# First layer norm: gain and shift rows loaded broadcast from memory instead of spread by TensorE, and fourteen warm-up products in a row

## Chip, cores and metric

The kernel runs on all 8 cores of one Trainium2 chip, each on its own 16 of the 128 graphs, 1,024 tokens. No core talks to another. The metric is the device time in microseconds of the slowest core, the median of repeated runs.

## What is computed

One transformer layer over graphs of 64 nodes with 512 features, in fp32:

```python
nx = _layernorm(x, ln1_g, ln1_b)          # (x - mu) * rsqrt(var + eps) * g + b
q = (nx @ Wq + bq).reshape(B, S, HEADS, HEAD_DIM)
k = (nx @ Wk + bk).reshape(B, S, HEADS, HEAD_DIM)
v = (nx @ Wv + bv).reshape(B, S, HEADS, HEAD_DIM)
scores = jnp.einsum('bqhd,bkhd->bhqk', q, k) / np.sqrt(HEAD_DIM)
scores = jnp.where(adj_mask[:, None, :, :], scores, NEG)
attn = jax.nn.softmax(scores, axis=-1)
out = jnp.einsum('bhqk,bkhd->bqhd', attn, v).reshape(B, S, H) @ Wo + bo
x = x + out
nx = _layernorm(x, ln2_g, ln2_b)
mlp = jax.nn.gelu(nx @ W1 + b1, approximate=False) @ W2 + b2
return x + mlp
```

## The kernel before

A core holds its 1,024 tokens as eight row groups of 128 tokens (`rows`, slots n = 0 to 7), four to a tile of 512. Every large product is made of three products of rounded halves: each weight chunk and each activation is cut into a high part (`cut_hi`, on ScalarE) and a remainder (`cut_lo`, on GpSimd, for two chunks on VectorE). There is no scheduler: each engine runs the list written out in its block, in that order, and semaphores between the lists set the pace.

This change concerns only the beginning, up to the first products with Wv. What each engine's list holds there:

- **SyncE** (from L282) issues loads into one queue, in order: row groups x0 and x1 (`load_x`, L269), the four 256 KB chunks of Wv (`load_wv`, L272), x2 and x3, the four chunks of Wq and of Wk (L281), the bias columns (L293), x4 to x7, and then rows that are needed later, among them broadcast loads: `bv_row` (L296), `bo_row` (L299), `g_row` (L300) and `b_row` (L301), each of which reads one 2 KB row of memory into all 128 partitions, between them the adjacency mask (L297) and Wo (L298).
- **ScalarE** issues two small loads of its own at the start, 2 KB each (L491, L492): the first layer norm's gain and shift, into partitions 0 and 32 of `ln1_rows`. Then it cuts the high parts of Wv's chunks 0, 1 and 2 as they land (L427), takes the first transposed row group out of PSUM (`out_zT(0)`, L437), cuts chunk 3, and goes on with `out_zT(1)`.
- **GpSimd** sets the identity matrix, a column of -0.5 and a square of ones (L334 to L338), then computes 1/sqrt(var + eps) of row group 0 (`norm_power`, L344), cuts the remainder of Wv's chunk 0 (L350), computes that of row group 1, and cuts chunks 1 and 2.
- **TensorE** waits for the constants, makes four warm-up products of the identity with itself (`warm_up`, L968), then `spread_ln1` (L962): two products of one row of ones with one row of `ln1_rows`, which put the gain and the shift into all 128 partitions of PSUM banks `ps_g` and `ps_b` (the two halves of `ps_o`). Three more warm-up products follow, then `turn(0)`, the four transposes of the normalised row group 0 (L868), two more warm-up products, and the four value units `first_v` (L854), each 12 products of 512 columns, with the transposes of the next row group after the sixth product.
- **VectorE** first takes the moments of row group 0 (L595, L600, L602) and the statistics of row group 1, then `centre(0)` (L614: subtract the mean, multiply by the gain out of `ps_g`), `normalise(0)` (L624: multiply by 1/sqrt, add the shift out of `ps_b`), the moments of row group 1, `centre(1)`, `normalise(1)`, the remainder of the transposed row group 0 (`lo_zT`, L630), the remainder of Wv's chunk 3 (L635), and then `row_stats(2)` and the same steps for row groups 2 and 3, with `lo_zT` of the group before in the middle.

After the value units TensorE goes through 8 units with Wq and Wk on this tile, the second tile, attention and the MLP, almost without a pause. `centre` and `normalise` read the gain and shift from PSUM for the eight row groups of the first layer norm, and from the SBUF rows `g_row` and `b_row` for the second.

Of the kernel before, what the change touches and what calls it, by code (L numbers as in the profile page):

```python
# [26 lines left out]
P = 128  # L27
GRAPHS, NODES, DIM, FF, HEADS = 128 // NCORES, 64, 512, 2048, 8
DH = DIM // HEADS
KC = DIM // P  # L30
# [6 lines left out]
SUBS = TILES * SL  # L37
# [4 lines left out]
QK_DONE = [ORDER[i].index(UNITS - 1) + 1 for i in range(TILES)]  # L42
HIDDEN0 = TILES * UNITS
STASH = 8
WARM_UP = (4, 3, 2)
RING = 8
EPS = 1e-5
NEG = -1.0e9
# [6 lines left out]
def build_program():  # L55
# [26 lines left out]
    with ctx:  # L82
# [26 lines left out]
        def at(name, slot, shape, dt=FP32):  # L109
            return nc.alloc_sbuf_tensor_at(name, shape, dt, offset=base + slot * CHUNK)  # L110
# [22 lines left out]
        probsT = at("probsT", 87, [P, HP, P])  # L133
        mask = at("mask", 88, [P, GRAPHS, NODES])
        z_next = at("z_next", 98, [P, SL, DIM])
        ln1_rows = at("ln1_rows", 92, [64, DIM])
        ones = at("ones", 93, [P, P])
        oT_hi, oT_lo = at("oT_hi", 90, [P, HP, P], F32R), at("oT_lo", 91, [P, HP, P], F32R)


# [10 lines left out]
        def bank(name, shape):  # L151
# [8 lines left out]
        ps_zT_other = ps_x1[:, :].rearrange("p (c t) -> p c t", c=KC)  # L160
        ps_acc = [ps_s[:, :, :, :].rearrange("p a b c -> p (a b c)"), ps_pT[:, :, :].rearrange("p a b -> p (a b)"),
                  ps_o[0][:, :], ps_o[1][:, :]]
        ps_g, ps_b = ps_o


        consts_set = sem("consts_set")
        ln1_loaded = [sem("ln1_g_loaded"), sem("ln1_b_loaded")]
        ln1_spread = sem("ln1_spread")
        ln2_loaded = [sem("ln2_g_loaded"), sem("ln2_b_loaded")]
        bv_loaded = sem("bv_loaded")  # L170
        bo_loaded = sem("bo_loaded")
# [94 lines left out]
        @block.sync  # L266
        def _(sp):
            def load_x(n):
                sp.dma_start(rows[:, n, :], x_v[n, :, :]).then_inc(x_loaded[n], 16)  # L269

            def load_wv(c):
                sp.dma_start(wv[2][:, c, :], chunked(Wv)[:, c, :]).then_inc(wv_loaded[c], 16)  # L272

            def load_w1(g):
                sp.dma_start(w1[g][2][:, :, :], w1_v[g, :, :, :]).then_inc(w1_loaded[g], 16)

            def load_w2(c):
                sp.dma_start(w2[c][2][:, :], w2_v[c, :, :]).then_inc(w2_loaded[c], 16)

            def load_square(parts, w, sems, c):  # L280
                sp.dma_start(parts[2][:, c, :], chunked(w)[:, c, :]).then_inc(sems[c], 16)  # L281

            load_x(0)
            load_x(1)
            for c in range(KC):
                load_wv(c)
            for n in range(2, SL):
                load_x(n)
            for c in range(KC):
                load_square(wq, Wq, wq_loaded, c)  # L290
            for c in range(KC):
                load_square(wk, Wk, wk_loaded, c)
            sp.dma_start(cols_sb[:, :], cols).then_inc(cols_loaded, 16)  # L293
            for n in range(SL, SUBS):
                load_x(n)
            sp.dma_start(bv_row[:, :], row(bv)).then_inc(bv_loaded, 16)  # L296
            sp.dma_start(adj_b[:, :, :], adj).then_inc(adj_loaded, 16)  # L297
            sp.dma_start(wo[2][:, :, :], chunked(Wo)).then_inc(wo_loaded, 16)  # L298
            sp.dma_start(bo_row[:, :], row(bo)).then_inc(bo_loaded, 16)  # L299
            sp.dma_start(g_row[:, :], row(ln2_g)).then_inc(ln2_loaded[0], 16)  # L300
            sp.dma_start(b_row[:, :], row(ln2_b)).then_inc(ln2_loaded[1], 16)  # L301
            load_w2(0)
            load_w2(1)

            sp.wait_ge(unit_done, UNITS + ORDER[1].index(K0 - 1) + 1)
            load_w1(0)
            sp.wait_ge(unit_done, UNITS + QK_DONE[1])
            load_w1(1)
            sp.wait_ge(unit_done, TILES * UNITS)
            load_w1(2)  # L310
            load_w1(3)

            sp.wait_ge(v_ready, SUBS)
            sp.dma_start(b2_row[:, :], row(b2)).then_inc(b2_loaded, 16)

            sp.wait_ge(s_done, SUBS)
            for c in range(2, 6):
                load_w2(c)
            sp.wait_ge(pv_done, SUBS)
            for c in range(6, 8):  # L320
                load_w2(c)
            sp.wait_ge(masked, SUBS)
            sp.wait_ge(o_done, SUBS)
            for c in range(8, FC):
                load_w2(c)
            for n in range(SUBS):
                sp.wait_ge(out_ready, n + 1)
                sp.dma_start(out_v[n, :, :], rows[:, n, :]).then_inc(out_stored, 16)
            sp.wait_ge(out_stored, 16 * SUBS)
# [3 lines left out]
        def _(pool):  # L333
            pool.memset(ident[:, :], 0.0).then_inc(consts_set, 1)  # L334
            pool.memset(neg_half[:, :], -0.5).then_inc(consts_set, 1)
            pool.memset(ones[:, :], 1.0).then_inc(consts_set, 1)
            pool.wait_ge(consts_set, 3)
            pool.affine_select(out=ident[:, :], in_=ident[:, :], compare_op=ALU.not_equal, fill=1.0, base=0,  # L338
                               pattern=[[-1, P]], channel_multiplier=1).then_inc(consts_set, 1)

# [81 lines left out]
        def _(act):  # L422
# [65 lines left out]
                   .then_inc(h_ready, 1)  # L488


            act.dma_start(ln1_rows[0:1, :], ln1_g.rearrange("(a n) -> a n", a=1)).then_inc(ln1_loaded[0], 16)  # L491
            act.dma_start(ln1_rows[32:33, :], ln1_b.rearrange("(a n) -> a n", a=1)).then_inc(ln1_loaded[1], 16)  # L492
            act.wait_ge(consts_set, 2)
            act.activation(table_probe[:, :], neg_half[:, :], ACT.Copy)
            for c in range(KC - 1):
# [92 lines left out]
        def _(dve):  # L588
# [15 lines left out]
            def centre(m):  # L604

                dve.wait_ge(moments_ready, m + 1)
                if m == 0:
                    dve.wait_ge(ln1_spread, 1)
                if m == SUBS:
                    dve.wait_ge(ln2_loaded[0], 16)  # L610
                if 2 <= m < SL or m >= SUBS:
                    dve.wait_ge(zT_done, m - 1)
                g = ps_g if m < SUBS else g_row
                dve.scalar_tensor_tensor(out=normed(m), in0=rows[:, m % SUBS, :], scalar=moments[:, m, 0:1],  # L614
                                         in1=g[:, :], op0=ALU.subtract, op1=ALU.mult).then_inc(centred, 1)

            def normalise(m):

                if m == SUBS:
                    dve.wait_ge(ln2_loaded[1], 16)  # L620
                dve.wait_ge(centred, m + 1)
                dve.wait_ge(rstd_ready, m + 1)
                b = ps_b if m < SUBS else b_row
                dve.scalar_tensor_tensor(out=normed(m), in0=normed(m), scalar=rstd[:, m, 0:1],  # L624
                                         in1=b[:, :], op0=ALU.mult, op1=ALU.add).then_inc(z_ready, 1)

# [71 lines left out]
                dve.tensor_tensor(rows[:, n, :], ps_acc[n % SL], rows[:, n, :], ALU.add).then_inc(out_ready, 1)  # L698


            dve.wait_ge(consts_set, 4)
            row_stats(0)
            mean_and_variance(0)
            row_stats(1)
# [92 lines left out]
        def _(pe):  # L797
# [156 lines left out]
                if c < FC - 1 and SL - 1 in subs:  # L954
                    ins.then_inc(mlp_done, 1)

            def spread_ln1():

                for r, ps in ((0, ps_g), (1, ps_b)):
                    pe.wait_ge(ln1_loaded[r], 16)  # L960
                    at_row = slice(32 * r, 32 * r + 1)
                    ins = pe.matmul(ps[:, :], ones[at_row, :], ln1_rows[at_row, :], start=True, stop=True)  # L962
                ins.then_inc(ln1_spread, 1)

            def warm_up(products):

                for _ in range(products):
                    pe.matmul(ps_unit[0][:, 0:P], ident[:, :], ident[:, :], start=True, stop=True)  # L968


            pe.wait_ge(consts_set, 4)
            warm_up(WARM_UP[0])
            spread_ln1()
            warm_up(WARM_UP[1])
            turn(0)
            warm_up(WARM_UP[2])
            for t, turn_next_at in enumerate((6, 6, 6, None)):
                first_v(t, turn_next_at)
            for u in range(Q0, K0):
# [80 lines left out]
```

## Times and profile before

| what | us |
|---|---|
| median of 3 runs (311.12 to 311.38) | 311.32 |
| time of the profiled execution | 310.26 |
| its span, from the first to the last instruction, on its slowest core (5) | 308.7 |
| spans of all cores | 306.7 to 308.7 |
| TensorE matmul busy on core 5 | 299.6 (97%) |
| VectorE, GpSimd, ScalarE busy | 145.7, 106.6, 93.0 |

The span is 1.56 us shorter than the execution's own time (310.26), and that execution was 1.06 us shorter than the median of the runs. All times inside the trace count from the first instruction of the core that is named. An idle time in square brackets is that of the engine just before the instruction, with what ended it. TensorE runs at one of two clock levels, 1.2 or 2.4 GHz; the column of the granted clock shows 1.00 in every stretch of the first 30 us, so the level is read from the pace of the products.

### The profile page before, as it was taken

What the parts mean: (1) busy time and instruction counts of PE and PEld (TensorE: products, weight loads), DVE (VectorE), ACT (ScalarE), POOL (GpSimd) and SP (SyncE); (2) the same over time, 40 slices, a digit from 0 to 9 for tenths busy, and PEclk for the clock granted to TensorE, in tenths of its full rate; (3) what the DMA queues carried; (4) which work ended last, traced back from release to release, by engine and by line L of the source; (5) the groups of instructions that cost most, each with busy time, mean ns of one, the idle gap of its engine ahead of it and who ended that gap; (6) DMA issues with size and microseconds to landing.
All of it is one profiled execution on the core that took longest, in us unless ns stands there. A gap on an engine that the chain in (4) does not pass through costs nothing.

```text
span 308.7 us, 5062 instructions; the slowest of 8 cores (306.7 to 308.7 us)
## 1 busy us (share of the span) xinstructions
PE 299.6 (97%) x1782; PEld 243.2 (79%) x1782; DVE 145.7 (47%) x244; ACT 93.0 (30%) x163; POOL 106.6 (35%) x94
## 2 busy tenths in 40 slices
PE   7999999999999999999999999999999999999993
PEld 4777888878886787777888888888888888888882
DVE  3867712467665646663697425453522212121123
ACT  2355254233335246555931131210010010101100
POOL 1618785961101736696399124500000000000000
PEclk9999999999999999999999999999999999999999
DMA  6999600000500590052550000000210000000003
GB/s 170 310 273 182 107 1 2 0 2 2 137 2 0 105 315 28 2 128 63 131 159 0 0 2 1 0 1 2 86 51 2 0 0 0 2 0 0 2 0 138
DMA packets 10014, 18.57 MB, mean 60 GB/s; under 512 B 1026, under 2 KB 1154, under 8 KB 9988
## 3 DMA queue, kind: packets, MB, share of 16 engines
q1 hardware_dynamic: 9984, 18.23, 22.4%
q8 instruction: 15, 0.25, 0.3%
q14 instruction: 11, 0.09, 0.1%
q10 hardware_dynamic: 4, 0.00, 0.0%
HBM read 16.14 MB, written 2.10 MB: 59 GB/s over the span
## 4 chain that ended last, share of the span: by engine, by line
PE 92%; DMA 2%; issue 2%; POOL 1%; SPq 1%; ACT 1%; DVE 0%; ACTq 0%; DVEq 0%; POOLq 0%
PE ps_unit L800 16%; PE ps_unit L802 15%; PE ps_unit L801 15%; PE ps_o L802 5%; PE ps_o L800 5%; PE ps_o L801 5%; PE ps_x L800 3%; PE ps_s L882 3%; PE ps_unit L854 3%; PE ps_x L802 2%; PE ps_x L801 2%; PE ps_s L802 2%; PE ps_s L801 2%; PE ps_s L800 2%; PE ps_pT L800 2%; PE ps_pT L802 2%
## 5 line engine op out<-in xcount | busy, mean ns | idle before, releaser
L689 DVE CAST h_hi<-h 128x512 fp32r<-128x512 f32 x32 | 16.4, 514 | 86.1 <-PE ps_o L802 86.0
L350 POOL TENSOR_TENSOR w_lo<-w_raw,w_hi 128x512 fp32r<-128x512 f32 x32 | 43.3, 1375 | 27.9 <-ACT w_hi L427 27.9
L800 PE MATMUL ps_unit<-yT_lo,w_hi 128*128 128x512 f32 x128 | 50.5, 394 | 0.1
L801 PE MATMUL ps_unit<-yT_hi,w_hi 128*128 128x512 f32 x128 | 49.9, 390 | 0.0
L802 PE MATMUL ps_unit<-yT_hi,w_lo 128*128 128x512 f32 x128 | 49.9, 390 | 0.0
L487 ACT ACTIVATE h<-ps_unit,cols_sb 128x512 f32<-128x512 f32 x24 | 16.5, 687 | 110.3 <-PE ps_unit L802 105.6
L344 POOL TENSOR_TENSOR rstd<-var_eps,neg_half 128x1 f32<-128x1 f32 x16 | 11.4, 716 | 51.1 <-DVE var_eps L602 51.0
L800 PEld LDWEIGHTS ps_unit<-yT_lo,w_hi 128*128 128x128 f32 x128 | 24.0, 188 | 5.3 <-issue 0.2
L802 PEld LDWEIGHTS ps_unit<-yT_hi,w_lo 128*128 128x128 f32 x128 | 24.0, 188 | 5.1
L801 PEld LDWEIGHTS ps_unit<-yT_hi,w_hi 128*128 128x128 f32 x128 | 24.0, 188 | 4.9
L691 DVE TENSOR_TENSOR h_lo<-h,h_hi 128x512 fp32r<-128x512 f32 x32 | 24.9, 777 | 3.3
L800 PE MATMUL ps_o<-w_lo,h_hi 128*128 128x512 f32 x64 | 24.9, 390 | 0.0
L802 PE MATMUL ps_o<-w_hi,h_lo 128*128 128x512 f32 x64 | 24.9, 389 | 0.0
L801 PE MATMUL ps_o<-w_hi,h_hi 128*128 128x512 f32 x64 | 24.9, 389 | 0.0
L427 ACT ACTIVATE w_hi<-w_raw 128x512 fp32r<-128x512 f32 x32 | 18.7, 621 | 0.0
L800 PEld LDWEIGHTS ps_o<-w_lo,h_hi 128*128 128x128 f32 x64 | 12.0, 188 | 2.5
L802 PEld LDWEIGHTS ps_o<-w_hi,h_lo 128*128 128x128 f32 x64 | 12.0, 188 | 2.5
L801 PEld LDWEIGHTS ps_o<-w_hi,h_hi 128*128 128x128 f32 x64 | 12.0, 188 | 2.5
L800 PE MATMUL ps_x<-wo_lo,oT_hi 128*128 128x512 f32 x32 | 13.0, 408 | 1.0 <-DVE oT_lo L667 0.9
L800 PE MATMUL ps_unit<-zT_lo,wk_hi 128*128 128x512 f32 x32 | 13.3, 415 | 0.0
L800 PE MATMUL ps_unit<-zT_lo,wq_hi 128*128 128x512 f32 x32 | 12.9, 403 | 0.3 <-POOL wq_lo L350 0.3
L595 DVE BATCH_NORM_STATS2 stats<-rows 128x6 f32<-128x512 f32 x16 | 11.0, 690 | 4.2 <-DMA rows<-x 3.8
(118 smaller groups left out, 573.1 us busy)
## 6 DMA issues: line engine op xcount, KB each, us to landing
w_raw<-W SPq DMA_DIRECT2D x16, 256.0 KB, 5.0
w_raw<-W SPq DMA_DIRECT2D x4, 1024.0 KB, 7.1
rows<-x SPq DMA_DIRECT2D x8, 256.0 KB, 8.3
out<-rows SPq DMA_DIRECT2D x8, 256.0 KB, 2.3
wv_raw<-Wv SPq DMA_DIRECT2D x4, 256.0 KB, 6.0
wq_raw<-Wq SPq DMA_DIRECT2D x4, 256.0 KB, 7.6
wk_raw<-Wk SPq DMA_DIRECT2D x4, 256.0 KB, 8.4
wo_raw<-Wo SPq DMA_DIRECT2D x1, 1024.0 KB, 15.3
```

Of the source, the lines that this page charges most:

```text
L344: pool.tensor_tensor(rstd[:, m, :], var_eps[:, m, :], neg_half[:, :], ALU.pow).then_inc(rstd_ready, 1)
L350: pool.tensor_tensor(lo, raw, hi.bitcast(FP32), ALU.subtract).then_inc(w_ready_pool, 1)
L427: act.activation(hi, raw, ACT.Copy).then_inc(w_hi_ready, 1)
L487: act.activation(h[:, q % RING, :], ps_unit[q % 2][:, :], ACT.Gelu, bias=b1_col[:, q % FC:q % FC + 1])\
L595: dve.bn_stats(stats[:, m, :], rows[:, m % SUBS, :]).then_inc(stats_ready, 1)
L689: dve.tensor_copy(h_hi[:, q % 2, :], h[:, q % RING, :]).then_inc(h_hi_ready, 1)
L691: dve.tensor_tensor(h_lo[:, q % 2, :], h[:, q % RING, :], h_hi[:, q % 2, :].bitcast(FP32), ALU.subtract)\
L800: pe.matmul(ps, lhs_hi, rhs_lo, start=start, stop=False)
L801: pe.matmul(ps, lhs_hi, rhs_hi, start=False, stop=False)
L802: return pe.matmul(ps, lhs_lo, rhs_hi, start=False, stop=stop)
L854: ins = pe.matmul(ps_unit[t % 2][:, :], (zT_hi, zT_lo)[lhs][0][:, c, own], wv[rhs][:, c, :], start=k == 0, stop=k == len(products) - 1)
L882: ins = pe.matmul(ps_s[part, hp, g, :], qT[i][part, hp, tokens], kT[i][part, hp, tokens], start=True, stop=True)
```

## The change

The two small loads of ScalarE, the rows they filled, the square of ones and the spreading by TensorE are gone. In their place SyncE loads gain and shift broadcast, 256 KB each in SBUF, into `ln1_g_row` and `ln1_b_row`: the gain behind x1, the shift behind Wv's chunk 0. `centre(0)` now waits for the gain's load and `normalise(0)` for the shift's; all eight row groups read the SBUF rows. TensorE makes fourteen warm-up products ahead of `turn(0)` and three behind it (before: four, three and two). VectorE no longer waits for the constants at its start.

```diff
-WARM_UP = (4, 3, 2)
+WARM_UP = (14, 3)
...
-        ln1_rows = at("ln1_rows", 92, [64, DIM])
-        ones = at("ones", 93, [P, P])
+        ln1_g_row, ln1_b_row = at("ln1_g_row", 92, [P, DIM]), at("ln1_b_row", 93, [P, DIM])
...
             load_x(0)
             load_x(1)
-            for c in range(KC):
+            sp.dma_start(ln1_g_row[:, :], row(ln1_g)).then_inc(ln1_loaded[0], 16)
+            load_wv(0)
+            sp.dma_start(ln1_b_row[:, :], row(ln1_b)).then_inc(ln1_loaded[1], 16)
+            for c in range(1, KC):
                 load_wv(c)
...
-            pool.memset(ones[:, :], 1.0).then_inc(consts_set, 1)
-            pool.wait_ge(consts_set, 3)
+            pool.wait_ge(consts_set, 2)
...
-            act.dma_start(ln1_rows[0:1, :], ln1_g.rearrange("(a n) -> a n", a=1)).then_inc(ln1_loaded[0], 16)
-            act.dma_start(ln1_rows[32:33, :], ln1_b.rearrange("(a n) -> a n", a=1)).then_inc(ln1_loaded[1], 16)
...
                 if m == 0:
-                    dve.wait_ge(ln1_spread, 1)
+                    dve.wait_ge(ln1_loaded[0], 16)
...
-                g = ps_g if m < SUBS else g_row
+                g = ln1_g_row if m < SUBS else g_row
...
             def normalise(m):
 
+                if m == 0:
+                    dve.wait_ge(ln1_loaded[1], 16)
...
-                b = ps_b if m < SUBS else b_row
+                b = ln1_b_row if m < SUBS else b_row
...
-            dve.wait_ge(consts_set, 4)
             row_stats(0)
...
-            pe.wait_ge(consts_set, 4)
+            pe.wait_ge(consts_set, 3)
             warm_up(WARM_UP[0])
-            spread_ln1()
+            turn(0)
             warm_up(WARM_UP[1])
-            turn(0)
-            warm_up(WARM_UP[2])
```

How the loads stand in SyncE's queue before, from its first:

```order
L266 UNCONDITIONAL_BRANCH
L269 DMA rows<-x 128x512 x2
L272 DMA wv_raw<-Wv 128x512 x4
L269 DMA rows<-x 128x512 x2
L281 DMA wq_raw<-Wq 128x512 x4
L281 DMA wk_raw<-Wk 128x512 x4
```

Two row groups and then the whole of Wv come first. The same queue with the change (`ln_g_row` and `ln_b_row` are the two broadcast rows of 256 KB):

```order
L263 UNCONDITIONAL_BRANCH
L266 DMA rows<-x 128x512 x2
L282 DMA ln_g_row<-ln_g 128x512
L269 DMA wv_raw<-Wv 128x512
L284 DMA ln_b_row<-ln_b 128x512
L269 DMA wv_raw<-Wv 128x512 x3
L266 DMA rows<-x 128x512 x2
```

The gain is now third and the shift fifth; Wv's chunk 0 has moved from third to fourth place, and its chunks 1 to 3 and everything behind them by two places. TensorE's list before, from its first instruction to the first value unit (`ps_zT` takes the transposes of `turn(0)`):

```order
L796 UNCONDITIONAL_BRANCH
L968 MATMUL ps_unit<-ident 128x128 x4
L962 MATMUL ps_o<-ln_rows,ones 128x512 x2
L968 MATMUL ps_unit<-ident 128x128 x3
L868 MATMUL ps_zT<-ident,z 128x128 x4
L968 MATMUL ps_unit<-ident 128x128 x2
L854 MATMUL ps_unit<-wv_hi,zT_hi 128x512 x4
```

The spreading stood between the first two groups of warm-up products. The same list with the change:

```order
L794 UNCONDITIONAL_BRANCH
L958 MATMUL ps_unit<-ident 128x128 x14
L866 MATMUL ps_zT<-ident,z 128x128 x4
L958 MATMUL ps_unit<-ident 128x128 x3
L852 MATMUL ps_unit<-wv_hi,zT_hi 128x512 x4
```

The two spreading products are gone, seven more warm-up products stand ahead of the transposes and one more behind them; what follows is unchanged.

## Rows read from the trace of the kernel before

**Rows 1.** The chain that ended last, core 5: start us, us, what.

```profile
3.35 5.94 DMA wv_raw<-Wv
...
9.60 0.58 ACT zT_hi L437
```

**Rows 2.** Timeline of TensorE, core 5: start us, us, instruction and count, idle before it.

```profile
2.07 2.05 PE L968 MATMUL ps_unit<-ident 128*128 128x128 f32 x8 [2.07 <-POOL ident L338]
...
10.42 2.04 PE L854 MATMUL ps_unit<-wv_hi,zT_hi 128*128 128x512 f32 x4 [0.41 <-ACT zT_hi L437]
...
14.56 1.07 PE L854 MATMUL ps_unit<-wv_lo,zT_hi 128*128 128x512 f32 x4
...
20.23 0.63 PE L868 MATMUL ps_x<-ident,z 128*128 128x128 f32 x4
```

**Rows 3.** The same for core 1.

```profile
10.10 1.17 PE L854 MATMUL ps_unit<-wv_hi,zT_hi 128*128 128x512 f32 x4 [0.20 <-ACT zT_hi L437]
...
18.90 0.63 PE L868 MATMUL ps_x<-ident,z 128*128 128x128 f32 x4
```

**Rows 4.** Span and mean granted clock of two cores.

```profile
core 1: 307.1 us, clock 0.999
...
core 5: 308.7 us, clock 0.998
```

**Rows 5.** Timeline of VectorE, core 5.

```profile
6.25 0.75 DVE L614 SCALAR_TENSOR_TENSOR z<-rows,moments,ps_o 128x512 f32<-128x512 f32 x1 [0.54 <-PE ps_o L962]
7.17 0.75 DVE L624 SCALAR_TENSOR_TENSOR z<-z,rstd,ps_o 128x512 f32<-128x512 f32 x1 [0.17 <-DVE z L614]
...
8.22 0.75 DVE L614 SCALAR_TENSOR_TENSOR z<-rows,moments,ps_o 128x512 f32<-128x512 f32 x1
9.54 0.75 DVE L624 SCALAR_TENSOR_TENSOR z<-z,rstd,ps_o 128x512 f32<-128x512 f32 x1 [0.57 <-POOL rstd L344]
...
12.39 0.68 DVE L595 BATCH_NORM_STATS2 stats<-rows 128x6 f32<-128x512 f32 x1
```

**Rows 6.** Load of x1, the second in the queue: issue start, time to landing.

```profile
L269 SPq DMA_DIRECT2D rows<-x x1: 415/415/415, 1.5 to 1.5; - x1
...
DMA to landing us min/median/max: 3.0/3.0/3.0
```

**Rows 7.** Load of Wv's chunk 2, the fifth in the queue.

```profile
L272 SPq DMA_DIRECT2D wv_raw<-Wv x1: 429/429/429, 2.9 to 2.9; - x1
...
DMA to landing us min/median/max: 6.0/6.0/6.0
```

**Rows 8.** Load of x3, the eighth in the queue.

```profile
L269 SPq DMA_DIRECT2D rows<-x x1: 439/439/439, 4.3 to 4.3; - x1
...
DMA to landing us min/median/max: 7.3/7.3/7.3
```

**Rows 9.** Later loads, first 30 us: issue line, KB, us to landing.

```profile
wo_raw<-Wo SPq DMA_DIRECT2D x1, 1024.0 KB, 15.3
...
b_row<-ln_b SPq DMA_DIRECT2D x1, 256.0 KB, 18.9
```

**Rows 10.** Timeline of SyncE's queue: when these two were issued.

```profile
14.23 0.63 SPq L298 DMA_DIRECT2D wo_raw<-Wo  x1
...
17.12 0.69 SPq L301 DMA_DIRECT2D b_row<-ln_b  x1
```

**Rows 11.** Three stretches of core 5: engines' busy us, granted clock, DMA share, GB/s.

```profile
5.00:6.00 1.00, 1.00 (x4) 0.00 (x0) 0.71 (x2) 0.00 (x0) 0.55 (x1) 1.00 0.29 102
30.20:33.30 3.10, 3.10 (x15) 2.56 (x14) 2.29 (x5) 0.69 (x1) 3.10 (x3) 1.00 0.95 79
16.00:17.00 1.00, 1.00 (x7) 0.79 (x6) 0.92 (x2) 0.33 (x1) 0.00 (x0) 1.00 0.91 313
```

**Rows 12.** `centre` on VectorE and the remainders cut on GpSimd: ns min/median/max, first and last start.

```profile
L614 DVE SCALAR_TENSOR_TENSOR z<-rows,moments,g_row x8: 745/752/1787, 72.1 to 187.3; 128x512 f32<-128x512 f32 x8
...
L614 DVE SCALAR_TENSOR_TENSOR z_next<-rows,moments,ps_o x4: 747/748/748, 26.4 to 36.1; 128x512 f32<-128x512 f32 x4
```

```profile
L350 POOL TENSOR_TENSOR wk_lo<-wk_raw,wk_hi x4: 1290/1292/1297, 27.1 to 32.4; 128x512 fp32r<-128x512 f32 x4
```

More of the change, by code:

```diff
@@ L162, in build_program @@
                   ps_o[0][:, :], ps_o[1][:, :]]
-        ps_g, ps_b = ps_o
         consts_set = sem("consts_set")
         ln1_loaded = [sem("ln1_g_loaded"), sem("ln1_b_loaded")]
-        ln1_spread = sem("ln1_spread")
         ln2_loaded = [sem("ln2_g_loaded"), sem("ln2_b_loaded")]
@@ L955, in down @@
                     ins.then_inc(mlp_done, 1)
[L957 to L963, printed above, removed]
             def warm_up(products):
```

## The prediction

> **What bounds the kernel now.** I read the chain that ended last first. After its first microseconds it is almost all TensorE, so what the beginning loses or gains reaches the end in full; the question is when TensorE gets into its stride. At the beginning the chain is not TensorE's: it runs through the load of Wv, which ends at 9.3 (3.35 + 5.94), then ScalarE's copy of the first transposed row group at 9.60 [rows 1], and only at 10.42 the first value product [rows 2]. Second, TensorE's own timeline, for its pace. On core 5 the first four value products take 2.04 us, the four from 14.56 on 1.07 [rows 2]: about 0.5 against 0.23 us for 512 columns, the lower and the upper of the two clock levels. TensorE had worked with short gaps since 2.07 and stayed at the lower level. On core 1 the very first four take 1.17 [rows 3], so this core was at the upper level at once. From the first value product to the last transposes of the stage core 5 needs 20.23 - 10.42 = 9.81 us, core 1 18.90 - 10.10 = 8.80. Third, the spans: core 5 is the slowest, 1.6 us behind core 1 [rows 4]. A late rise of the clock thus costs the slowest core about 1.0 us, and that is what this change can win. Fourth, VectorE's timeline [rows 5]: `centre(0)` at 6.25, after 0.54 us of waiting for the spreading; `normalise(0)` at 7.17; then without much rest to `row_stats(2)` at 12.39. Fifth, the loads.
>
> **When the rows arrive.** This is the largest term. `normalise(0)` starts at 7.17 today and will need the shift's row, now fifth in the queue. Today's fifth load is issued at 2.9 and lands 6.0 us later, at 8.9 [rows 7]. That is the lower bound if a broadcast row costs what any 256 KB load costs there: between x1 (1.5 + 3.0 = 4.5) [rows 6] and x3 (4.3 + 7.3 = 11.6) [rows 8] six loads land, one per 1.2 us. But a broadcast row is no ordinary load in this trace. Wo lands at 14.2 + 15.3 = 29.5 and `b_row` at 17.1 + 18.9 = 36.0 [rows 9, 10]; in these 6.5 us three broadcast rows land, 2.2 us each. In the stretch of `g_row` alone the DMA engines are 95% busy and move 79 GB/s, against 313 in a stretch of weights [rows 11]: 256 KB take all of its 3.1 us. So the extra over an ordinary load of the beginning is 0 to 1.9 us for each row, and I take 2.2 - 1.2 = 1.0, because that rate, like the start, is of loads that run into each other. Two rows then put the shift at 8.9 + 2.0 = 10.9 (ends 8.9 and 12.7), and `normalise(0)` **3.7 us later**. The gain, third, comes earlier than that and sets nothing.
>
> Wv moves too. Its chunk 2 becomes seventh: between today's fifth (8.9) and eighth (11.6), some 10.7, plus 2.0 for the rows, about 12.7 where it was 8.9. ScalarE cuts it before it copies the transposed row group, so the first value product comes about as late as through the rows, 3.7 us. Chunk 3 becomes eighth, 13.6 plus one ScalarE pass of about 0.6 (that of zT_hi is 0.58 [rows 1]), 14.2; VectorE needs it shortly before `row_stats(2)`. The three delays run side by side, so one of them counts. x2, x3 and Wq slip by about as much as their users do. The rows and weights behind them have the whole of the Wq and Wk units as cover; if that cover went, `b_row` would be next, and the second layer norm needs it tens of microseconds later (first `centre` from it at 72.1 [rows 12]).
>
> **What is given back on VectorE.** `normalise(1)` waits 0.57 us for GpSimd's 1/sqrt at 9.54. Without that wait it would start at 8.22 + 0.75 + 0.17 = 9.14 [rows 5]. GpSimd has cut chunk 0 by then in the new order, so **-0.4**.
>
> **What the SBUF rows cost.** `centre` and `normalise` read the rows from SBUF instead of PSUM. Taken alone that is free: 752 ns in the middle against 748 [rows 12]. But the slowest `centre` that reads `g_row` took 1,787 ns, while those that read PSUM never took more than 748, even while GpSimd cut four chunks of Wk (1.29 us each, between 27.1 and 33.7) [rows 12]. So an operation with both operands in SBUF can stand behind a GpSimd cut, and now all sixteen of the first layer norm can. On the path are those of groups 0 to 3. GpSimd cuts Wv's chunk 0 around `normalise(0)` and chunk 1 just when `normalise(1)` may start, since both wait for the same 1/sqrt. Bounds: 0, and twice 1.0. I take one collision, **+1.0** (1.79 - 0.75). Groups 4 to 7 collide with the cuts of Wk, but their transposes come only after the first Wk unit, so this hides. The Trainium skill (SBUF — State Buffer, "Who interferes with whom") has the rule: a VectorE instruction with two SBUF inputs and a GpSimd instruction that reads SBUF exclude each other, and the second one is fully blocked. The trace agrees (1,787 against 748 ns). By it both `normalise` steps would be held, and the sum below would be about 1 us longer.
>
> **What the warm-up wins.** Fourteen products in a row start at 2.07; eight halves take 2.05 us at the lower level [rows 2], so fourteen products are at most 28/8 x 2.05 = 7.2 us and end by 9.3, earlier if the clock rises in between. They end before `turn(0)` can start (10.9 + 0.75 = 11.7), so they delay nothing. If the clock rises in them and stays, the slowest core gains what separates it from core 1: 9.81 - 8.80, **-1.0**. Bounds: 0 and -1.6, the whole difference of the spans [rows 4].
>
> **At nothing:** the removed spreading (its only waiter, `centre(0)`, is no longer the last thing waited for), the three products behind `turn(0)` (they run while ScalarE copies), the memset of ones, ScalarE's two small loads, and VectorE's wait for the constants; all of them lie ahead of 7.17, where `normalise(0)` now waits for the row anyway.
>
> **The sum** for core 5: 3.7 - 0.4 + 1.0 - 1.0 = **+3.3 us**. The profiled execution took 310.26, which gives 313.6; it was 1.06 us below the median of the runs, which I carry over: 311.32 + 3.3 = **314.6**.
>
> **The rivals.**
> - *The clock falls again.* Between the end of the warm-up (9.3 or earlier) and `turn(0)` (11.7) TensorE has nothing to do for 2.4 us or more. No row of this trace shows it idle for so long once it has worked. If it comes back at the lower level, the 1.0 is not won: +4.3, 315.6. The Trainium skill (TensorE: Matmul & The Clock Gate, "What's actually happening") calls the lower level the default, which activity lifts and idleness restores; no run here has shown the fall. Chance 0.15.
> - *A broadcast row costs what any load costs.* For it: the beginning is slow anyway (102 GB/s between 5 and 6 us [rows 11]), so the rows may fill idle engines. The shift lands at 8.9: 1.7 - 0.4 + 1.0 - 1.0 = +1.3, 312.6. Chance 0.20.
> - *Each takes the 3.1 us of `g_row` in full.* The shift lands at 12.7: +5.1, 316.4. Chance 0.07.
> - *Faster: the rows come in the gap.* Between 5 and 6 us the engines are busy for 0.29 of the time [rows 11]. If both rows land in such gaps and push nothing, the shift is there by 7.2, no collision falls on the path and only the clock counts: -1.0, 310.3. It decides at a delay of 1.4 us (0.4 given back, 1.0 by the clock): a shift that lands before 8.6, or before 7.6 if one collision remains. Against it: today's fifth load is no earlier than 8.9. Chance 0.09.
> - *No difference that shows:* delay and clock cancel, 311.3. Chance 0.04.
>
> **How the numbers follow.** The forecast keeps 0.45. A measurement here can tell about 0.2%, 0.6 us, from no change. Faster is the fourth rival alone, 0.10 rounded up; no change is the last one and the lower part of the second, 0.08; slower is the rest, 0.82. The range from 311.3 to 316.6 leaves out the fourth rival and the case of full-price rows with the clock lost on top, and holds the others with the bounds of the collisions.
>
> **What would show it.** In the new profile: the shift's load landing near 10.9, `normalise(0)` waiting for it; one `normalise` or `centre` of the first two groups near 1.8 us; `row_stats(2)` on VectorE about 4.3 us later than 12.39; the first four value products in 1.2 us on every core; the spans of the cores closer together. Wrong it would be if the shift landed before 8.6, or if the first value product came at 11 or earlier.

## The result and the profile after

The changed kernel takes **316.61 us** in the median of 4 runs (316.42 to 317.16) against 311.35 (311.12 to 311.48) of the kernel before on the same chip: ratio **1.0173**, 95% interval 1.0155 to 1.019. It is slower by 5.3 us. Forecast were 314.6 and a range from 311.3 to 316.6, whose upper end it just passes. The profiled execution took 316.72. Times and ratios here and below are of executions in the chip's usual, faster state.

The spans come first, three cores of the eight:

```profile
core 2: 315.2 us, clock 0.984
core 3: 309.8 us, clock 0.994
...
core 5: 311.6 us, clock 0.995
```

Core 5, the slowest before and the one the sum was made for, lost 2.9 us [rows 4]; core 3 lost 2.5 (307.3 before), and core 2, now the slowest, 6.8 (308.4 before). The spans have moved apart, from 2.0 us between fastest and slowest core to 5.4. In three of the four runs core 2 takes 314.9 to 315.2 us and core 3 309.8 to 311.5; in the fourth it is the other way round, 311.0 and 315.6.

The chain that ended last, core 2 (start us, us, what):

```profile
2.90 11.37 DMA ln_b_row<-ln_b
14.50 1.20 DVE z L623
15.83 1.09 PE ps_zT L866 x4
16.92 1.28 PE ps_unit L958 x6
18.20 2.67 PE ps_unit L852 x6
```

Where the load of Wv stood before [rows 1], the shift's row stands now: 11.37 us from issue to landing, where the load in the same fifth place took 6.0 [rows 7]. `normalise(0)` follows it at once, then the transposes. On six of the eight cores the chain begins with this row; on core 0 it goes through a load of Wv (9.93 us), on core 4 through one of x (8.91).

TensorE on core 2 (start us, us, instruction and count, idle before it), against [rows 2]:

```profile
1.94 6.24 PE L958 MATMUL ps_unit<-ident 128*128 128x128 f32 x28 [1.94 <-POOL ident L337]
15.83 1.09 PE L866 MATMUL ps_zT<-ident,z 128*128 128x128 f32 x4 [7.65 <-DVE z L623]
...
17.87 2.04 PE L852 MATMUL ps_unit<-wv_hi,zT_hi 128*128 128x512 f32 x4
...
27.73 0.63 PE L866 MATMUL ps_x<-ident,z 128*128 128x128 f32 x4
...
32.29 0.39 PE L798 MATMUL ps_unit<-zT_lo,wq_hi 128*128 128x512 f32 x1
```

The warm-up is over at 8.18, then TensorE idles for 7.65 us, and the first four value products take 2.04 us again: the lower clock level. (The warm-up's 28 halves took 6.24 us here and 5.07 on core 5, where 28 at the lower level would take 7.2; so the clock had risen in it.) The last row is the first product with Wq. From it to the end of the span every core takes 282.8 to 283.9 us here and 282.9 to 284.0 in the kernel before, so all that the change costs lies ahead of it.

VectorE on core 2 and then on core 5, against [rows 5]:

```profile
9.77 0.75 DVE L611 SCALAR_TENSOR_TENSOR z<-rows,moments,ln_g_row 128x512 f32<-128x512 f32 x1 [3.71 <-DMA ln_g_row<-ln_g]
14.50 1.19 DVE L623 SCALAR_TENSOR_TENSOR z<-z,rstd,ln_b_row 128x512 f32<-128x512 f32 x1 [3.98 <-DMA ln_b_row<-ln_b]
...
17.25 1.69 DVE L623 SCALAR_TENSOR_TENSOR z<-z,rstd,ln_b_row 128x512 f32<-128x512 f32 x1 [0.51 <-POOL rstd L343]
...
20.54 0.68 DVE L592 BATCH_NORM_STATS2 stats<-rows 128x6 f32<-128x512 f32 x1
```

```profile
10.45 1.81 DVE L623 SCALAR_TENSOR_TENSOR z<-z,rstd,ln_b_row 128x512 f32<-128x512 f32 x1 [3.11 <-DMA ln_b_row<-ln_b]
...
13.83 1.68 DVE L623 SCALAR_TENSOR_TENSOR z<-z,rstd,ln_b_row 128x512 f32<-128x512 f32 x1 [0.51 <-POOL rstd L343]
...
17.13 0.68 DVE L592 BATCH_NORM_STATS2 stats<-rows 128x6 f32<-128x512 f32 x1
```

On both cores VectorE waits twice for a row and then, as before, for 1/sqrt; the second `normalise` takes 1.7 us and not 0.75. All eight cores, from their timelines (us from the start of the span):

| core | shift row landed | `normalise(0)` | first value product | first Wq product, before | first Wq product, after |
|---|---|---|---|---|---|
| 0 | 12.39 | 12.62 | 15.55 | 24.05 | 29.75 |
| 1 | 12.68 | 12.91 | 15.84 | 23.48 | 30.15 |
| 2 | 14.27 | 14.50 | 17.87 | 25.41 | 32.29 |
| 3 | 9.40 | 9.63 | 12.72 | 24.41 | 26.96 |
| 4 | 13.53 | 13.76 | 16.75 | 24.54 | 30.89 |
| 5 | 10.22 | 10.45 | 14.44 | 24.79 | 28.67 |
| 6 | 12.21 | 12.45 | 15.38 | 25.17 | 29.67 |
| 7 | 11.79 | 12.02 | 15.21 | 23.65 | 29.40 |

`normalise(0)` started at 7.2 before, on core 7 at 7.4. It is 5.1 us later in the mean (12.29), and the first Wq product 5.3 (29.72 against 24.44): the delay is all there when `normalise(0)` starts, and what comes behind adds 0.2.

What the loads do meanwhile, on core 2 (stretch, busy us of PE, PEld, DVE, ACT and POOL, granted clock, DMA share, GB/s), against [rows 11]:

```profile
7.00:8.00 1.00, 1.00 (x6) 0.96 (x5) 0.00 (x0) 0.00 (x0) 0.00 (x0) 1.00 0.75 70
...
10.00:11.00 1.00, 0.00 (x0) 0.00 (x0) 0.52 (x1) 0.00 (x0) 0.00 (x0) 1.00 0.78 100
11.00:12.00 1.00, 0.00 (x0) 0.00 (x0) 0.00 (x0) 0.00 (x0) 0.00 (x0) 0.69 0.85 90
12.00:13.00 1.00, 0.00 (x0) 0.00 (x0) 0.00 (x0) 0.00 (x0) 0.00 (x0) 0.50 0.82 184
```

In the stretches at 7, 10 and 11 us the DMA engines are busy for three quarters of the time and more and move 70 to 100 GB/s, about what they moved with `g_row` alone, 79. From 8 to 10 us, left out here, they move 131 and 199. The granted clock falls from 1.00 to 0.50 in the pause, between 11 and 12 us.

### The profile page after: what moved, and what is told of

Same layout as the page of the kernel before. It is cut to its first block, busy times and chain, and to the rows that moved or that the text cites. A ratio compares the mean times of both kernels' runs of the same rounds, so it can differ in the third digit from the quotient of the medians.

```text
span 315.2 us, 5083 instructions; the slowest of 8 cores (309.8 to 315.2 us)
## 1 busy us (share of the span) xinstructions
PE 300.1 (95%) x1794; PEld 245.8 (78%) x1794; DVE 151.0 (48%) x244; ACT 93.2 (30%) x163; POOL 110.8 (35%) x93
## 4 chain that ended last, share of the span: by engine, by line
PE 90%; DMA 4%; issue 2%; DVE 2%; POOL 1%; SPq 1%; ACT 0%; DVEq 0%; ACTq 0%; POOLq 0%
PE ps_unit L798 15%; PE ps_unit L800 14%; PE ps_unit L799 14%; PE ps_o L798 5%; PE ps_o L800 5%; PE ps_o L799 5%; DMA ln_b_row<-ln_b 4%; PE ps_x L798 3%; PE ps_s L880 3%; PE ps_unit L852 3%; PE ps_x L800 2%; PE ps_x L799 2%; PE ps_s L798 2%; PE ps_pT L798 2%; PE ps_s L800 2%; PE ps_s L799 2%
## 5 line engine op out<-in xcount | busy, mean ns | idle before, releaser
L343 POOL TENSOR_TENSOR rstd<-var_eps,neg_half 128x1 f32<-128x1 f32 x16 | 14.5, 906 | 52.4 <-DVE var_eps L599 52.3
```

The costliest lines, as they stand in the source:

```text
L343: pool.tensor_tensor(rstd[:, m, :], var_eps[:, m, :], neg_half[:, :], ALU.pow).then_inc(rstd_ready, 1)
```

## The experiments

Thirteen kernels ran. "Row late" is the landing of the shift's row on its latest core; "first Wq" the start of the first Wq product, on the latest core and in the mean, from the profiled execution.

| what was run | time, us | ratio to before (95%) | row late | first Wq, latest / mean |
|---|---|---|---|---|
| the change | 316.61 | 1.0173 (1.0155 to 1.019) | 14.27 | 32.29 / 29.72 |
| e1, rows from 128 copies | 313.8 | 1.0076 (1.0048 to 1.0104) | 9.85 | 28.23 / 27.75 |
| e9, four copies, four transfers | 313.87 | 1.0089 (1.0069 to 1.0109) | 10.58 | 29.62 / 28.30 |
| e11, one row, four transfers | 315.01 | 1.0112 (1.0091 to 1.0133) | 12.46 | 30.04 / 29.11 |
| e12, four copies, one transfer, in blocks | 319.36 | 1.0278 (1.0259 to 1.0297) | no landing record | 35.90 / 32.78 |
| e13, four copies, one transfer, interleaved | 315.26 | 1.0068 (1.0043 to 1.0093) | 9.56 | 28.10 / 27.26 |
| e10, rows ahead of x0 | 317.88 | 1.0218 (1.0193 to 1.0242) | 8.78 | 33.48 / 30.43 |
| e7, before + two broadcast loads | 317.43 | 1.0176 (1.015 to 1.0202) | unused | 32.99 / 29.46 |
| e8, before + two ordinary loads | 313.4 | 1.0063 (1.0042 to 1.0084) | unused | 27.96 / 27.54 |
| e2, warm-up into the pause | 316.35 | 1.0167 (1.0136 to 1.0199) | 14.42 | 31.85 / 29.57 |
| e3, before, longer warm-up | 310.42 | 0.997 (0.995 to 0.999) | none | 27.68 / 24.71 |
| e4, before, rows copied to SBUF | 314.31 | 1.0093 (1.0065 to 1.0121) | none | 26.80 / 26.16 |
| e5, e1 with the rows in PSUM | 312.93 | 1.0054 (1.0031 to 1.0076) | 10.49 | 28.33 / 27.04 |
| e6, GpSimd's cut held back | 316.04 | 1.0148 (1.012 to 1.0177) | 14.80 | 31.58 / 29.40 |

The kernel before took 311.2 to 311.5 us in all of these series, but 310.47 beside e12 and 313.32 beside e13; the ratios compare within a series. Beside e13 the granted clock of cores 0 to 3 was lower in the kernel before as well (0.98 to 0.99), so for e13 the landing of the row and the first Wq product count for more than the ratio.

### Is it the row that is dear, or the place?

**e1**: the change, but each row is read from an input that holds it 128 times.

```diff
-            sp.dma_start(ln1_g_row[:, :], row(ln1_g)).then_inc(ln1_loaded[0], 16)
+            sp.dma_start(ln1_g_row[:, :], ln1_g_t).then_inc(ln1_loaded[0], 16)
```

(the shift's row likewise; the copies are made with the inputs)

> The changed kernel, but gain and shift come from 128 x 512 inputs that already hold 128 copies of the row (copies made with the inputs), so that each partition reads its own 2 KB of memory; place in the queue and volume stay. Theory (128 readers of one 2 KB row are what makes the load slow): the shift lands on every core at 8.5 to 10 us instead of 9.4 to 14.3, normalise(0) starts at 9 to 10, median 312.5 to 313.5. Rival (two more loads of 256 KB ahead of Wv are the cost, whatever they read): the shift lands as in the changed kernel, median 316 to 317.

The shift landed at 9.07 to 9.85 on all cores, and the time is 3.0 us less than the change's (1.0173 less 1.0076, of 311.4); 313.8 us is a little above what was expected. The windows of core 2 show what a row from 128 copies does to the loads:

```profile
7.00:8.00 1.00, 0.36 (x4) 0.17 (x2) 0.07 (x1) 0.00 (x0) 0.00 (x0) 1.00 0.93 293
...
11.00:12.00 1.00, 0.72 (x4) 0.75 (x5) 0.89 (x4) 0.80 (x2) 0.37 (x1) 0.50 1.15 365
```

293 and 365 GB/s where the change moves 70 and 90. Place, volume and form of the transfer are those of the change; the same bytes read from one row by 128 partitions thus cost 3.0 us of time. The rest, 2.4 us, stays with ordinary loads and with rows that lie in SBUF (e5, below).

**e9, e11, e12, e13** take apart what about the one row is dear: the number of partitions that read it, or the form of the transfer.

```diff
+            for j in range(4):
+                sp.dma_start(ln1_g_row[32 * j:32 * j + 32, :], ln1_g_c[j:j + 1, :].to_broadcast([32, DIM])).then_inc(ln1_loaded[0], 16)
```

e9 is this (`ln1_g_c` holds the row four times, the waits go to 64); e11 has the same loop with the one row as the source of all four; e12 and e13 have one transfer again, from a source of shape [4, 32, 512] that repeats within a copy, and of [32, 4, 512], where partition p reads copy p mod 4.

> The changed kernel, but each row is held four times in memory and loaded by four transfers, each of one copy into 32 partitions; volume and place in the queue stay. Theory (readers of one 2 KB row hold each other up, so fewer readers for each copy cost less): from x1's landing to the shift's, summed over the two cores that share a memory, 9.5 to 12 us instead of 14.5 to 15 in the changed kernel and 9.3 to 10.3 with 128 copies; median 313.5 to 315.5. Rival (reading any row more than once costs the whole price): sums above 13.5, median 316 to 317.

> The control for the run with four copies: each row again in four transfers of 32 partitions, but all four read the one row. Theory A (what costs is that 128 partitions read the same 2 KB): the rows land as late as in the change, the shift at 12 to 14 us on the later core of each pair, and the time is that of the change, ratio 1.016 to 1.020 (316.4 to 317.6 us). Theory B (one transfer of 256 KB from a single row is spread badly, and four smaller transfers are spread well): the shift lands at 9.5 to 10.6 us on all cores and the time is that of the four copies, ratio 1.007 to 1.011 (313.5 to 314.8 us).

> The fourth corner: four copies of each row in memory, but one transfer of 128 partitions for each row, 32 partitions to a copy. So far: one transfer from one row 316.6 us, four transfers from one row 315.0, four transfers from four copies 313.9, one transfer from 128 copies 313.8. Theory A (the number of partitions that read the same 2 KB sets the price, and splitting helps only because it spreads these reads out): the shift lands by 10.6 us on all cores, ratio 1.007 to 1.010 (313.6 to 314.6 us). Theory B (splitting is what helps, and the copies matter less): the shift lands at 11.3 us or later on the later core of each pair, ratio 1.011 to 1.018 (314.8 to 317.0 us).

> The fourth corner again, with the source read in another order: four copies of each row, one transfer of 128 partitions, partition p reading copy p mod 4, so that the outermost dimension of the source is 32 and not 4. In the run before, with 32 neighbouring partitions to a copy, the outermost dimension was 4 and normalise(0) started at 13.8 to 18.7 us. Theory A (the number of partitions that read the same 2 KB sets the price): normalise(0) starts by 10.8 us on all cores, ratio 1.007 to 1.010 (313.5 to 314.6 us), and the run before was slow only by the way in which its outermost dimension spread it. Theory B (splitting is what helps): normalise(0) starts at 11.5 us or later on the later core of each pair, ratio 1.011 to 1.018 (314.8 to 317.0 us). If it is as slow as the run before (ratio over 1.02), the form of the source costs by itself and neither theory is tested.

e9 came out as the reading by few partitions would have it. e11 met neither theory in full: its ratio lies at the upper end of theory B, but the shift lands at up to 12.46. Four transfers from the one row win back more than half of what e1 does (0.0061 of 0.0097). e12 met neither either, and was far worse. e13 then gave about the ratio of e1, with the shift at 8.3 to 9.6 on all cores. The two `normalise(0)` of core 3, e12 first, then e13:

```profile
18.73 0.75 DVE L627 SCALAR_TENSOR_TENSOR z<-z,rstd,ln_b_row 128x512 f32<-128x512 f32 x1 [8.91 <-DMA ln_b_row<-ln_b_c]
```

```profile
9.42 1.84 DVE L627 SCALAR_TENSOR_TENSOR z<-z,rstd,ln_b_row 128x512 f32<-128x512 f32 x1 [1.51 <-DMA ln_b_row<-ln_b_c]
```

Same copies, same bytes, one transfer each: only the order of the source's dimensions differs, and it is worth 9 us at this place. The Trainium skill (DMA: Bandwidth & Descriptors, "Why a DMA increments its semaphore by 16 and not by 1") says how: the slowest dimension of an access pattern sets how many of the 16 engines a transfer uses, and an outermost dimension of 4 leaves it 4. The trace agrees in direction; how many engines moved e12's rows it does not show. With that set apart, e13 against the change says that four copies in one transfer are enough, though its source also has one dimension more. That the one row is dear when 128 partitions read it in one transfer is shown by e1 against the change, where nothing else differs. The number of readers is not the whole of it: in e11 all 128 partitions still read the one row, and between e11 and e9, which differ in the copies alone, there is only 0.0023, with intervals that overlap. Why splitting helps so much is not shown.

**e10**: both rows ahead of x0, in the first two places of the queue.

> The changed kernel with gain and shift as the very first loads, ahead of x0 and x1, so that their price shows with nothing ahead of them. Theory (each row costs about 3 us by itself wherever it stands): the gain lands 3 us or more after the first packets, near 5.5, the shift near 8 to 9, x0 and x1 behind it, median 315 to 318. Rival (the price comes of mixing with the loads around it): the shift lands by 6, median 312 to 314.

It is slower still, and the shift lands at 6.9 to 8.8, where the second load of the kernel before, x1, lands at about 4.5 [rows 6]: (8.8 - 4.5) / 2 = up to 2.1 us more for a row even in the first places. What comes behind slips: x0 landed at 7.6 to 10.7, x1 at 8.3 to 11.4.

### Is it the wait for the rows, or what they push back?

**e7** and **e8** leave the kernel before as it is, with the rows spread by TensorE, and only add two loads that nothing reads, in the places of the change's rows: from the one row (e7), and from 128 copies (e8). ScalarE waits for both after the value units.

```diff
-            for c in range(KC):
+            sp.dma_start(extra_g[:, :], row(ln1_g)).then_inc(extra_loaded[0], 16)
+            load_wv(0)
+            sp.dma_start(extra_b[:, :], row(ln1_b)).then_inc(extra_loaded[1], 16)
+            for c in range(1, KC):
```

> The kernel before with nothing changed but two more loads in SyncE's queue, at the places that gain and shift have in the changed kernel: the same broadcast rows, into SBUF that nothing reads; the layer norm's rows are still spread by TensorE. Theory (the broadcast loads delay Wv as much as they delay the layer norm, either alone would cost most of the time): Wv's chunk 2 lands at 12 to 16 us, the first value product comes at 14 to 17, median 314 to 316. Rival (only VectorE's wait for the rows matters): below 312.

> The same with two ordinary loads (128 copies of the row in memory) in place of the broadcast ones. Theory: Wv's chunks land 1.2 to 2.4 us later, the median is 0.8 to 1.8 above the kernel before, 312.0 to 313.0. Rival (slack in ScalarE's and VectorE's order hides them): 311.2 to 311.6.

e7 costs as much as the whole change, with `normalise(0)` on time. ScalarE and VectorE on its slowest core, core 0:

```profile
12.33 0.63 ACT L432 ACTIVATE wv_hi<-wv_raw 128x512 fp32r<-128x512 f32 x1 [8.95 <-DMA wv_raw<-Wv]
15.38 0.63 ACT L432 ACTIVATE wv_hi<-wv_raw 128x512 fp32r<-128x512 f32 x1 [2.41 <-DMA wv_raw<-Wv]
```

```profile
7.18 0.75 DVE L631 SCALAR_TENSOR_TENSOR z<-z,rstd,ps_o 128x512 f32<-128x512 f32 x1 [0.17 <-DVE z L621]
```

So Wv alone, pushed back by the loads, gives the loss, and the wait for the shift beside it costs nothing more: delays side by side, as the prediction had it. Both e7 and e8 cost more than was expected of them. e8 puts the price of two ordinary loads in these places at about 2.0 us (1.0063); e7 against e8 puts that of reading one row at 3.5 (1.0176 less 1.0063, of 311.4).

### What is the clock worth?

**e2** is the change with 36 warm-up products in place of 14, which reach into the pause; **e3** the kernel before with `WARM_UP = (4, 4, 4)`.

```diff
-WARM_UP = (14, 3)
+WARM_UP = (36, 3)
```

> The changed kernel with 36 warm-up products ahead of turn(0) instead of 14, so that TensorE works until about 13 us while the shift is on its way. Theory A (the clock's fall in the pause costs what a late rise cost before): granted clock 1.00 from its rise on, first four value products in 1.2 us on all cores, median 315.6 (1.0 less than the changed kernel). Theory B (VectorE's chain sets the pace of the value stage, a slow TensorE hides behind it): the same clock, but at most 0.4 us less, 316.2 to 316.6.

> The kernel before with 4, 4 and 4 warm-up products instead of 4, 3 and 2, which fill the pauses ahead of turn(0) and ahead of the first value product; rows still spread by TensorE. If a fuller beginning lifts the clock ahead of the first value product on all cores and this is what separates the cores of the kernel before: first rise by 10.5 us on most cores, spans within 1 us of each other, median 310.3 to 310.8. Rival (the rise comes when it comes, or VectorE bounds): rises still spread from 9.7 to 15.3, median 311.3.

TensorE in e2, core 0:

```profile
1.94 10.00 PE L958 MATMUL ps_unit<-ident 128*128 128x128 f32 x72 [1.94 <-POOL ident L337]
...
14.85 1.17 PE L852 MATMUL ps_unit<-wv_hi,zT_hi 128*128 128x512 f32 x4 [0.53 <-ACT zT_hi L436]
16.88 0.70 PE L852 MATMUL ps_unit<-wv_hi,zT_lo 128*128 128x512 f32 x2 [0.86 <-DVE zT_lo L629]
```

The clock stays up on six of the eight cores, the first four products take 1.17 us, and then TensorE waits 0.86 us for VectorE: what the clock gives is handed on to the wait. The time is that of the change. A second look agrees: from a `normalise(0)` of 0.75 us to the first Wq product e2 takes 17.2 us on the three such cores at the upper level, the change 17.1 to 17.2 at the lower. e3, with no load more, is 0.3% faster than the kernel before: 310.42 against 311.2 us, the fastest kernel of this study. That the clock did this is likely, not shown: its profiled execution was an untypical one (312.18, Wv late on core 4), in which the first four products take 1.16 to 1.17 us on four cores, against three before.

### What do the rows in SBUF cost?

**e4**: the kernel before, with ScalarE copying the two spread rows from PSUM to SBUF; the first layer norm reads them there from group 1 on (`centre` and `normalise`). **e5**: e1 with the landed rows copied the other way, to PSUM. **e6**: the change, with GpSimd waiting ahead of its cut of chunk 1.

```diff
-                g = ps_g if m < SUBS else g_row
+                g = ps_g if m == 0 else ln1_g_sb if m < SUBS else g_row
```

```diff
+            pool.wait_ge(z_ready, 2)
```

> The kernel before, rows still spread by TensorE, but ScalarE copies them out of PSUM into SBUF while it waits for Wv, and row groups 1 to 7 read the SBUF copies (group 0 still PSUM). Theory (an operation with both operands in SBUF stands behind GpSimd's cut): normalise(1) takes 1.7 us instead of 0.75 on all cores, row_stats(2) 0.9 later, median 0.3 to 0.9 above the kernel before (311.6 to 312.2). Rival (the operand's place costs nothing on the path): normalise(1) 0.75 us, median 311.3.

> The run with tiled rows, but ScalarE copies each row into PSUM as it lands, and VectorE reads PSUM as in the kernel before. Theory (with the rows in SBUF, normalise(0), centre(1) and normalise(1) stand behind GpSimd's cuts, 1.5 to 2 us together on the path): all of them 0.75 us, the copy costs 0.5 to 0.6 once, median 312.4 to 313.3, 0.5 to 1.4 below the tiled rows in SBUF (313.8). Rival (those collisions hide behind Wv's late chunks): 313.8 to 314.4.

> The changed kernel, with GpSimd waiting for normalise(1) before it cuts Wv's chunks 1 and 2. Theory (the collision at normalise(1) is on the path): normalise(1) takes 0.75 instead of 1.69 us on all cores, but VectorE's own cut of chunk 3 meets GpSimd's more often, median 0.4 to 0.9 below the changed kernel, 315.7 to 316.2. Rival: 316.4 to 316.9.

e4 costs 3.1 us, more than expected. Its first Wq product is 1.7 us later in the mean: `centre(1)` takes 1.8 and `normalise(1)` 1.7 on nearly all cores. Another 1.1 to 1.3 us are lost far behind the layer norm, on every core. VectorE, then TensorE, on core 3 of e4:

```profile
136.65 1.78 DVE L663 TENSOR_TENSOR probs<-probs,rowmax 128x512 f32<-128x512 f32 x1 [0.46 <-DVE rowmax L661]
138.35 0.74 DVE L677 TENSOR_TENSOR oT_lo<-ps_o,oT_hi 128x256 fp32r<-128x256 f32 x2
```

```profile
139.35 0.47 PE L810 MATMUL ps_x<-wo_lo,oT_hi 128*128 128x512 f32 x1 [1.25 <-DVE oT_lo L677]
```

A softmax step starts 0.06 us after the first of four GpSimd sums in a row (from 136.59 on, 5.92 us) and takes 1.78. In the kernel before the same step starts at 134.90, ahead of the sums (from 135.22 on), and takes 0.92. The two had moved against each other by some 0.4 us: a second collision, and no price of the rows themselves, which are not read there. What moved them was not traced. In e5 all operations of the first layer norm take 0.75 us, and it is ahead of e1 by 0.7 us (1.0054 against 1.0076), with intervals that overlap. From `normalise(0)` to the first Wq product it takes 16.6 us in the mean and e1 18.0, so the rows in SBUF cost e1 1.4 us there; half of that goes on the copy, behind which `normalise(0)` starts at 10.4 and not at 9.7. In e6 `normalise(1)` takes 0.75 on every core, but `normalise(0)` still up to 1.8 on some, and the time is not told apart from the change's. On the cores where `normalise(0)` met nothing, from it to the first Wq product e6 takes 16.6 to 16.9 us and the change 17.1 to 17.2.

## Where the prediction was right and where it was wrong

**Direction and place were right.** The kernel is slower, the loss lies ahead of the first Wq product, the chain runs through the fifth load on the slowest core, and `normalise(0)` waits for it on all.

**The step that failed is the first term, "3.7 us later".** The mechanism was right; the term was too small, in two ways. First, the price: "the extra over an ordinary load of the beginning is 0 to 1.9 us for each row, and I take 2.2 - 1.2 = 1.0". The shift landed at 14.27 on core 2, (14.27 - 8.9) / 2 = 2.7 us for each row, beyond the upper end; in the mean of the cores it landed at 12.1, or 1.6 each. Second, the core: the sum was made for core 5, the slowest before, as if the delay were the same on all. On core 5 the shift came at 10.22, `row_stats(2)` 4.74 us later (forecast 4.3), and the span grew by 2.9 (forecast 3.3). That is near in part by luck: its first Wq product came 3.9 us later, and the rest of its span was 1.0 shorter, which no term has. And the time is that of the slowest core, and the rows' delay differs by 5 us between cores. The bound of 3.1 us for a full-price row came from one core's later loads, and said nothing of how much later the other core of a pair may be served. In the mean of the cores `normalise(0)` came 5.1 us later, 1.4 more than forecast, and what follows it came to +0.2 where the other terms made -0.4: 3.3 + 1.4 + 0.6 = 5.3.

**Wv and the rows side by side: right as far as it was tried.** e7 shows that Wv alone, as late, gives the whole loss. A kernel in which only the rows are late did not run.

**"If the clock rises in them and stays": the -1.0 was not won.** It rose in the warm-up and fell in the pause: the rival that the prediction gave 0.15, together with rows dearer than taken. The range had left out just that pair. The trace agrees with the rule cited there from the Trainium skill (TensorE: Matmul & The Clock Gate, "What's actually happening"): with TensorE idle the granted clock went from 1.00 to 0.50, and the first four value products took 1.62 to 2.04 us where 1.2 was expected on every core. In the sum this is 1.0 too little. But the clock's fall is not what cost it: e2 keeps the clock up on six cores and gains nothing that shows, as TensorE then waits for VectorE. With the loads late there was no 1.0 to win; where no load is late, e3 won 0.8, with the clock as its likely cause.

**"One collision, +1.0": it came, and on every core**, `normalise(1)` at 1.69 us against 0.75 (+0.94). On core 5 `normalise(0)` collided too (1.81), as the second end had it. The rule from the Trainium skill (SBUF — State Buffer, "Who interferes with whom") agrees with both. How much of it reached the end stays open: from `normalise(0)` to the first Wq product the change needs 17.4 us in the mean, the kernel before 17.2, so little; by e6 it is 0.8 us (1.0173 less 1.0148), with intervals that overlap and the collisions of `normalise(0)` left in.

**"-0.4": not won.** `normalise(1)` waits 0.51 us for 1/sqrt, as before (0.57), but for another reason. GpSimd had cut chunk 0 by then, as forecast; its own operation took longer. 1/sqrt of row group 1 on core 5, before and after:

```profile
8.89 0.55 POOL L344 TENSOR_TENSOR rstd<-var_eps,neg_half 128x1 f32<-128x1 f32 x1
```

```profile
12.76 0.97 POOL L343 TENSOR_TENSOR rstd<-var_eps,neg_half 128x1 f32<-128x1 f32 x1 [1.04 <-DVE var_eps L599]
```

It now runs beside a `centre(1)` that reads both operands from SBUF. In e5, where `centre(1)` reads PSUM and runs beside it too, it takes 0.55, and `normalise(1)` starts 0.92 us after `centre(1)`; in the change 1.27. So the 0.4 was there, and the rows in SBUF took it back: the prediction had priced VectorE standing behind GpSimd, and not GpSimd behind VectorE.

**"At nothing": right, as far as the trace shows.** The chain of core 2 lists the three products behind `turn(0)`. But on every core the first value product starts 0.25 us after ScalarE's copy of the transposed row group ends (0.24 on core 5 before), so they hold nothing up. TensorE's wait for the constants at its start is no longer than before (1.94 us on core 2, 2.07 on core 5 before).

**"The spans of the cores closer together": wrong**, they are 5.4 us apart.

In all: of the 5.3 us (5.4 by the ratio), some 2.0 to 2.4 are two more loads ahead of Wv (e8, e1; in e1 with the rows in SBUF) and 3.0 to 3.5 are 128 partitions reading one row in one transfer (the change against e1, e7 against e8). The clock and the removed products have no part that shows.

## What to carry to other kernels

A load in front of a queue is paid for by everything behind it, whether or not anyone waits for it: price what it pushes back first. A row that 128 partitions read from one place is dear among early loads; if it must be loaded, hold it a few times in memory and interleave the copies, with a long outermost dimension. No loaded form was as fast here as the spreading by TensorE (1.0054 at best, e5). Make the sum for the core that will be slowest after the change, and take a spread between the cores into the range.

## What the runs showed of the hardware that was not expected

- Two cores share the delay unevenly, and their sum hardly moves. From x1's landing to the shift's the cores of the change take 6.91 and 8.06, 9.93 and 4.59, 8.82 and 5.77, 7.81 and 6.65 us (cores 0 and 1, 2 and 3, 4 and 5, 6 and 7): sums of 15.0, 14.5, 14.6 and 14.5. With 128 copies the sums are 9.3 to 10.3, with four interleaved ones 7.6 to 8.3. In the fourth run the spans of cores 2 and 3 are exchanged, so which core of a pair is served late does not seem fixed. Why it goes by pairs was not tried.
- Four copies of a row, interleaved, do as well as 128 (shift by 9.56 and 9.85, ratios 1.0068 and 1.0076).
- A small GpSimd operation takes 0.97 us in place of 0.55 beside a VectorE operation with both operands in SBUF (1/sqrt of row group 1, the change against e5).
- The order of a source's dimensions moved `normalise(0)` on core 3 from 9.42 to 18.73 us.
- In e4, whose change lies in the beginning, VectorE and GpSimd collide near 137 us; TensorE waits 1.1 to 1.3 us for it on every core.
